# Mixture heads of an eight-core layer kernel: another order of the lead-in, and the scaling of the expert outputs on ScalarE

**Profile.** The page is one execution under the profiler, slowest core; times in us unless marked ns, Lnnn a source line. Parts: engine busy times, 40 slices in busy tenths (PEclk is TensorE's granted clock), DMA queues, the critical chain, the costliest instruction groups (busy, mean ns, idle before and its releaser), DMA issues.

```text
span 277.1 us, 6118 instructions; the slowest of 8 cores (272.7 to 277.1 us)
## 1 busy us (share of the span) xinstructions
PE 238.7 (86%) x2297; PEld 191.0 (69%) x2297; DVE 192.8 (70%) x538; ACT 99.5 (36%) x225; POOL 63.0 (23%) x99
## 2 busy tenths in 40 slices
PE   6599296789984889999999799499799899999994
PEld 2585193679953656677988545277678469999993
DVE  2599999934475597714787927648978448977886
ACT  2445234223132566796231237522424012112220
POOL 2359910050038000001020323348421000000000
PEclk9669869999997799999999959958979999889999
DMA  6699400000000003600000000655796002870000
GB/s 171 202 293 293 176 0 1 2 0 2 0 1 1 2 1 130 237 4 2 0 2 2 0 2 7 248 172 181 247 303 223 0 0 63 275 233 4 0 4 19
DMA packets 6717, 24.28 MB, mean 88 GB/s; under 512 B 1184, under 2 KB 1440, under 8 KB 6176
## 3 DMA queue, kind: packets, MB, share of 16 engines
q1 hardware_dynamic: 6400, 22.40, 25.1%
q10 hardware_dynamic: 288, 1.49, 1.9%
HBM read 23.70 MB, written 0.13 MB: 86 GB/s over the span
## 4 chain that ended last, share of the span: by engine, by line
PE 65%; DVE 23%; issue 4%; ACT 3%; POOL 2%; DMA 1%; POOLq 0%; DVEq 0%; ACTq 0%
PE psum L777 59%; DVE area L1539 4%; DVE area L1489 3%; PE psum L909 2%; DVE area L1701 2%; POOL small_work L1880 2%; PE psum L793 1%; DMA X<-in_x_dram 1%; DVE H L1843 1%; ACT area L707 1%; DVE small_work L1292 1%; PE psum L1021 1%; DVE area L1495 1%; DVE area L1469 1%; DVE X L1611 1%
## 5 line engine op out<-in xcount | busy, mean ns | idle before, releaser
L777 PE MATMUL psum<-area 128*64 128x65 f32 (+7 forms) x1248 | 98.2, 272 | 4.3 <-DVE area L1408 1.4
L777 PEld LDWEIGHTS psum<-area 128*64 128x64 f32 (+5 forms) x1248 | 82.2, 148 | 17.6 <-issue 5.5
L1880 POOL TENSOR_TENSOR small_work<-small_work,pw 128x1 f32<-128x1 f32 (+1 forms) x16 | 9.2, 577 | 113.5 <-DVE small_work L1294 88.9
L1539 DVE TENSOR_REDUCE area<-psum 128x2 f32<-128x512 f32 x32 | 19.8, 674 | 6.7 <-PE psum L777 6.7
L753 ACT ACTIVATE area<-psum 128x128 f32<-128x128 f32 x34 | 9.4, 278 | 36.0 <-PE psum L777 34.8
L707 ACT ACTIVATE area<-psum 128x512 f32<-128x512 f32 x24 | 12.6, 597 | 22.4 <-PE psum L777 22.4
L1701 DVE TENSOR_REDUCE area<-psum 128x2 f32<-128x512 f32 x24 | 15.1, 683 | 5.9 <-PE psum L777 5.8
L620 ACT ACTIVATE area<-psum 128x512 f32<-128x512 f32 x32 | 17.3, 599 | 4.6 <-PE psum L777 4.5
L909 PE MATMUL psum<-identb,area 128*96 128x128 bf16 x128 | 11.9, 255 | 6.5 <-DVE area L1489 6.3
L777 PE MATMUL psum<-AT,w_mamba 128*128 128x128 f32 x128 | 15.8, 278 | 0.8 <-DVE area L1645 0.5
L909 PEld LDWEIGHTS psum<-identb,area 128*96 128x96 bf16 x128 | 10.9, 152 | 8.1 <-DVE area L1489 6.7
(11 more groups left out here) (279 smaller groups left out, 393.7 us busy)
## 6 DMA issues: line engine op xcount, KB each, us to landing
area<-in_experts_dram SPq DMA_DIRECT2D x31, 384.0 KB, 4.4
w_mamba<-in_mamba_dram SPq DMA_DIRECT2D x1, 2816.0 KB, 14.7
w_mamba<-in_mom_dram SPq DMA_DIRECT2D x1, 2440.0 KB, 11.3
w_fexp<-in_fexp_dram SPq DMA_DIRECT2D x1, 2056.0 KB, 22.0
w_w_in<-in_w_in_dram ACTq DMA_DIRECT2D x1, 1288.0 KB, 8.6
w_w_in<-in_experts_dram SPq DMA_DIRECT2D x3, 384.0 KB, 4.4
w_ctx<-in_ctx_dram SPq DMA_DIRECT2D x1, 512.0 KB, 4.9
w_rot<-in_rot_dram SPq DMA_DIRECT2D x1, 512.0 KB, 15.4
```

What stands on the lines that cost most here:

```text
L777: return nc.tensor.matmul(out, lhsT, rhs, start=first, stop=last)
L1539: nc.vector.tensor_reduce(b.MX[:, i, h:h + 2], shaped(K.bank(("xs", i, g, p)), (2, T)), AX.X, ALU.max).then_inc(*K.step("vector", ("x_max" ...
L1880: nc.gpsimd.tensor_tensor(out, base, pw[:, 0:out.shape[-1]], ALU.pow).then_inc(*K.step("pool", name))
```

**Timings so far.**

| what | value |
|---|---|
| median of the runs | 280.16 us (279.39 to 294.85) |
| profiled execution, its own time | 278.87 us |
| its span, slowest core | 277.1 us (cores 272.7 to 277.1) |
| mean granted clock, die 0 and die 1 | 0.913 and 0.920 |
| PE, DVE, ACT, POOL busy | 238.7, 192.8, 99.5, 63.0 us |
| chain that ended last | PE 65%, DVE 23%, issue 4%, ACT 3%, POOL 2% |
| ACT, one activation of 128x128 from PSUM (L753) | 278 ns, x34 |
| DVE, one maximum over 128x512 (L1701) | 683 ns, x24 |
| first and last row maximum of the heads (L1701) begin | 166.6 and 204.6 us |

**Task.**

```python
logits = jnp.einsum('hbtd,dn->hbtn', q, Wgate)
w, idx = jax.lax.top_k(jax.nn.softmax(logits), K)        # then normalised to full[..., R]
rw = full.transpose(3, 1, 2, 0)
mask = (rw != 0)
qe = einsum('hbtd,hde->hbte', q, Wq_exp) * mask          # R experts of each head
ke = einsum('hbtd,hde->hbte', k, Wk_exp) * mask
ve = v * mask
attn = jax.nn.softmax(jnp.einsum('rbqhd,rbkhd->rbhqk', qe, ke) / D ** 0.5, axis=-1)
o = jnp.einsum('rbhqk,rbkhd->rbqhd', attn, ve)
o = jnp.einsum('rbthd,rbth->bthd', o, rw)                # the experts' outputs, scaled and summed
o = o * silu(hidden_states @ Wg)
return o.reshape(b, t, VAL_DIM) @ Wo
```

**Modification.** Six things, of which the diff shows the core. (1) In the lead-in TensorE makes the raw keys of heads 0 to 3 before the queries of heads 0 to 3, then the masks and the first product of head 0; the raw keys and queries of the later heads move behind, into the loop. (2) The first product of head 1 stands between the scores and the shift of head 0. (3) The idle products that keep TensorE active move: 2 before the query projection and 2 before the raw keys, none before head 0's first product (2 before) and its scores (4 before). (4) The rows of the maxima are negated by ScalarE. (5) The scaling of a head's six expert outputs is six ScalarE activations with a scale per row; VectorE forms the scales ("shares"), and sums one head later; the last head stays on VectorE. (6) The routing weights of both row tiles are normalised in one pass, later.

```diff
-WARM = dict(start=12, fT=5, fr=3, aT=1, aem=1, as0=2, at0=4, aoF=4, tT=4,
+WARM = dict(start=12, fT=5, fr=3, aT=1, aq=2, aek=2, aem=1, aoF=4, tT=4,
             tout=3, eT=9, gate_up=3)
 
...
-        b.CO = view(0, 11736, [P, AR])
+        b.CO = [view(0, 12128 + 8 * k, [P, AR]) for k in range(2)]
...
-                sp.wait_ge(*K.ready("vector", ("anm", h)))
+                sp.wait_ge(*K.ready("scalar", ("anm", h)))
...
+                projected("ak", b.AK)
+                yield
                 act.wait_ge(*K.ready("vector", ("a_shifted", i)))
                 nc.scalar.activation(b.r2d[i][1], b.r2d[i][0], ACT.Exp).then_inc(*K.step("scalar", ("a_exp", i)))
-                yield
-                projected("ak", b.AK)
                 if i == NT - 1:
-                    queries_low(0)
                     raw_keys(0)
                     raw_keys(1)
+                    queries_low(0)
+                    raw_keys(2)
+                    raw_keys(3)
+                    queries(0)
                 yield
                 act.wait_ge(*K.ready("tensor", ("av", i)))
                 nc.scalar.copy(b.AV[:, i, :, 0:AV], shaped(K.bank(("av", i)), (AH, AV))).then_inc(
...
                                      K.bank(("at", h, g)), ACT.Exp, scale=AD ** -0.5).then_inc(
                                          *K.step("scalar", ("weights_a", h, g), frees=("at", h, g)))
 
+            def mom_rows_out(h):
+                act.wait_ge(*K.ready("tensor", ("am", h)))
+                if h >= 2:
+                    act.wait_ge(*rows_in(h - 2))
+                nc.scalar.activation(b.ANT[h % 2][:, :], K.bank(("am", h))[0:AR, 0:P], ACT.Copy, scale=-1.0).then_inc(
+                    *K.step("scalar", ("anm", h), frees=("am", h)))
+
+            def mom_scaled(h):
+                act.wait_ge(*K.ready("vector", ("shares", h)))
+                if h >= 1:
+                    act.wait_ge(*K.ready("vector", ("summed", h - 1)))
+                ps = shaped(K.bank(("ao", h))[:, 0:AR * VW], (AR, VW))
+                for r in range(AR):
+                    nc.scalar.activation(b.TMP[:, r, :], ps[:, r, 0:AV], ACT.Copy, scale=b.CO[h % 2][:, r:r + 1]).then_inc(
+                        *K.step("scalar", ("scaled", h) if r == AR - 1 else None, frees=("ao", h)))
+
             def mom_heads():
-                queries(0)
+                mom_rows_out(0)
                 queries_low(1)
                 queries(1)
                 act.wait_ge(*K.ready("tensor", "ag"))
                 nc.scalar.activation(b.AG[:, :], K.bank("ag"), ACT.Tanh, scale=0.5).then_inc(*K.step("scalar", "thag"))
-                raw_keys(2)
-                raw_keys(3)
-                for p in range(2, AH // 2):
-                    queries_low(p)
-                    queries(p)
                 for n in range(AH):
                     for g in range(RH):
                         mom_weights(n, g)
                     if n == 0:
-                        for h in range(HSLOTS, AH):
-                            raw_keys(h)
+                        mom_rows_out(1)
+                        raw_keys(4)
+                        raw_keys(5)
+                        queries_low(2)
+                        queries(2)
+                    if n == 1:
+                        queries_low(3)
+                        queries(3)
+                    if n == 2:
+                        raw_keys(6)
+                        raw_keys(7)
+                    if n + 2 < AH:
+                        mom_rows_out(n + 2)
+                    if n >= 1:
+                        mom_scaled(n - 1)
...
+                stay_warm(ps, "aq", i)
...
+                    mom_raw_keys(0, HSLOTS)
                     mom_queries(0)
-                    mom_raw_keys(0, 2)
+                    mom_masks(0)
                 yield
                 ps = take(("av", i))
                 mm(ps, b.AT[:, 0, own_of(i)], w_av[:, 0, :], True, False)
                 if i == NT - 1:
-                    mom_masks(0)
+                    mom_max(0)
                 mm(ps, b.AT[:, 1, own_of(i)], w_av[:, 1, :], False, True).then_inc(*K.step("tensor", ("av", i)))
 
...
+                if h == 0:
+                    stay_warm(banks[0], "aek")
...
-                if h == 0:
-                    stay_warm(banks[0], "as0")
...
-                if h == 0:
-                    stay_warm(banks[0], "at0")
...
+            def mom_shift(h):
+
                 pe.wait_ge(*rows_in(h))
                 for g in range(RH):
                     r = slice(AD * g, AD * g + 1)
-                    mm(banks[g], onesb[r, :], b.NM[h % HSLOTS][r, :, :].unsqueeze(2).broadcast_to([1, ARP, NT, P]),
+                    mm(K.bank(("at", h, g)), onesb[r, :], b.NM[h % HSLOTS][r, :, :].unsqueeze(2).broadcast_to([1, ARP, NT, P]),
                        False, True).then_inc(*K.step("tensor", ("at", h, g)))
                 K.name_last("tensor", ("at", h))
...
-                mom_max(0)
                 mom_masks(1)
-                ps = take("ag")
+                ps = take("ag", VALUE_BANKS)
                 pe.wait_ge(*K.ready("pool", "own_turned"))
-                times_rows(ps, b.ATO, w_ag).then_inc(*K.step("tensor", "ag"))
+                mm(ps, b.ATO[:, 0, :], w_ag[:, 0, :], True, False)
                 mom_turn_max(0)
-                mom_raw_keys(2, 2)
+                mm(ps, b.ATO[:, 1, :], w_ag[:, 1, :], False, True).then_inc(*K.step("tensor", "ag"))
                 mom_masks(2)
-                mom_queries(HSLOTS)
-                mom_max(1)
                 for n in range(AH):
                     mom_scores(n)
                     if n == 0:
+                        mom_max(1)
+                    mom_shift(n)
+                    if n == 0:
                         mom_turn_max(1)
                         mom_masks(3)
-                        mom_raw_keys(HSLOTS, HSLOTS)
                     if n + 2 < AH:
                         mom_max(n + 2)
-                    if n + HSLOTS < AH:
-                        mom_masks(n + HSLOTS)
+                    if n >= 1 and n + 3 < AH:
+                        mom_masks(n + 3)
+                    if n == 0:
+                        mom_raw_keys(4, 2)
+                        mom_queries(4)
+                    if n == 2:
+                        mom_raw_keys(6, 2)
                     if n >= 1:
                         mom_weigh(n - 1)
...
-                if i == 0:
-                    routed(i)
-
-            def routed(i):
-
...
+            def mom_shares(h):
                 if h >= 2:
-                    dve.wait_ge(*rows_in(h - 2))
-                nc.vector.tensor_scalar(b.ANT[h % 2][:, :], K.bank(("am", h))[0:AR, 0:P], -1.0, None,
-                                        ALU.mult).then_inc(*K.step("vector", ("anm", h), frees=("am", h)))
-
-            def mom_combine(h):
+                    dve.wait_ge(*K.ready("scalar", ("scaled", h - 2)))
                 dve.wait_ge(*K.ready("tensor", ("weighed_a", h)))
                 ps = shaped(K.bank(("ao", h))[:, 0:AR * VW], (AR, VW))
-                chain(nc.vector.reciprocal(b.CO[:, :], ps[:, :, AV]))
-                chain(nc.vector.tensor_tensor(b.CO[:, :], b.CO[:, :], b.RWO[:, h, :], ALU.mult))
-                chain(nc.vector.tensor_tensor(b.TMP[:, :, :], ps[:, :, 0:AV],
-                                              b.CO[:, :].unsqueeze(2).broadcast_to([P, AR, AV]), ALU.mult),
-                      frees=("ao", h))
+                chain(nc.vector.reciprocal(b.CO[h % 2], ps[:, :, AV]))
+                nc.vector.tensor_tensor(b.CO[h % 2], b.CO[h % 2], b.RWO[:, h, :], ALU.mult).then_inc(
+                    *K.step("vector", ("shares", h)))
+
+            def mom_sum(h):
+                if h == AH - 1:
+                    dve.wait_ge(*K.ready("vector", ("shares", h)))
+                    ps = shaped(K.bank(("ao", h))[:, 0:AR * VW], (AR, VW))
+                    chain(nc.vector.tensor_tensor(b.TMP[:, :, :], ps[:, :, 0:AV],
+                                                  b.CO[h % 2].unsqueeze(2).broadcast_to([P, AR, AV]), ALU.mult),
+                          frees=("ao", h))
+                else:
+                    dve.wait_ge(*K.ready("scalar", ("scaled", h)))
                 nc.vector.tensor_reduce(b.AO[:, h * AV:(h + 1) * AV], b.TMP[:, :, :].rearrange("p r c -> p c r"), AX.X,
-                                        ALU.add).then_inc(*K.step("vector"))
+                                        ALU.add).then_inc(*K.step("vector", ("summed", h)))
 
             def mom_heads():
                 mom_keys(0)
                 mom_max(0)
-                mom_rows_out(0)
                 mom_keys(1)
+                mom_keys(2)
+                mom_max(1)
                 dve.wait_ge(*K.ready("scalar", "thag"))
                 nc.vector.scalar_tensor_tensor(out=b.AG[:, :], in0=b.AG[:, :], scalar=1.0, in1=K.bank("ag"),
```

(82 more changed lines are left out.)

**Estimate beforehand.** The prediction took TensorE and VectorE to limit the heads in turns, and TensorE the stages behind. From 280.2 us it took 2.2 (idle), 2.0 (half clock) and 1.5 (earlier head 0), giving 274.5 us, range 270 to 279.

**Outcome.** New time over old: 0.9935, so faster.

The changed kernel takes 279.01 us (median of 20 runs, 277.37 to 280.75) against 280.8 us for the kernel before, run beside it: a ratio of 0.9935, 95% interval 0.9913 to 0.9956. It is faster by 0.65%, within 2%. Forecast were 274.5 us with a range of 270 to 279.

The account below looks back on a forecast made before the run.

Parts of the forecast that it names:

- head 0's maxima come forward: Lead-in of the mixture heads: the new order starts head 0 earlier, estimated to save 1.5 us.
- the 2.2 us of idle time are removed and the clock then does not fall: Lead-in, 176 to 188 us: 2.2 us of TensorE idle time removed, and 4.00 us at half clock become 2.0.
- these two steps together win 5.7 us: Lead-in: 2.2 us idle time, 2.0 us half clock and 1.5 us earlier start of head 0, 5.7 us saved.
- the heads from the third on break even: Mixture heads: VectorE loses 0.56 us of scaling per head, but a new loop takes 4.8 against 4.64; no net gain.
- The loop through ScalarE: Heads: 4.8 us a head; if scaling costs in full, 1.7 a head, 286.4 us; slower by over 2%: chance 0.06.
- the later stages pass the gain on: Stages behind the heads, bound by TensorE: they pass the gain on, with no term of their own.
- the 0.28 that the prediction took as its bound: Scaling on ScalarE in the heads: six activations at most 0.28 us each, 1.7 us a head.

**Why the prediction was wrong.**

The main cause of the outcome, 0.65% instead of 2%: the new order brings the heads forward, but it doesn't end the half clock of TensorE in the heads, it moves it. Its pauses on TensorE take the clock to 1.2 GHz in front of dense work. (In the kernel before half clock stands behind pauses too, from 172 us on, but there they were not filled.) Between 155 and 217 us a core stands at half clock for 15.8 us before the change and for 17.5 after it (means of the eight cores). It is shown by filling the pauses: with 19 idle products at two places, and nothing else changed but that two PSUM banks are taken earlier for them, that time is 0.8 us, and the same kernel went from a ratio of 0.9935 to 0.9736 (0.9663 to 0.981).

- **That head 0's maxima come forward** was right, and was undersized. I estimated 1.5 us; they are turned 3.2 us earlier (165.8 to 162.6 us, medians of the cores), by the order and by the clock, which from 156 to 164 us stands at 1.00 on all eight cores, where it had been down to 0.50 on four. How much is due to which was not run apart.
- **That the 2.2 us of idle time are removed and the clock then does not fall** is the step that failed. It was to save 4.2 us (2.2 of waiting and 2.0 of half clock) between the turn of head 0's maxima and that of head 3's; it saved 2.0 (18.6 to 16.6 us, medians of the cores), and with the pauses filled it is 12.3 us, a saving of 6.3. The idle time moved, from 172 to 180 us to 164 to 168 us, where TensorE is busy 2.37 of 4 us: 0.71 us of waiting for the rows of head 0's maxima, 0.92 us for VectorE's maxima of head 1. The change had also taken out the six idle products ahead of head 0's first product and scores. All eight cores are at or near 0.50 from 168 to 176 us and come back between 178 and 181 us; the 24 products of the later heads' keys and queries, which the new order puts there, take 3.85 us, against 2.24 us with the pause filled. I read one core's half-clock stretch as tied to its pause, and did not look for what pause the new order would make. I also counted 4 us of it, where that core stands at half clock for 10.2 us, from 179 to 189 us. The Trainium skill, "TensorE: Matmul & The Clock Gate", Part 1, states that a gate sets this clock by how busy TensorE has been recently; the trace agrees: filled from 2.37 to 4.00 busy of 4 us, the clock behind stayed at 1.00.
- **That these two steps together win 5.7 us** came true by luck. Head 3's turn is 5.5 us earlier (184.5 to 179.0 us), as the start won 1.7 us more than forecast and the stretch from head 0 to head 3 some 2 us less.
- **That the heads from the third on break even**, with VectorE relieved and the scaling queued on ScalarE, failed too, by 4.0 us, and this term is where the forecast sum misses the measured time: with it 274.5 us becomes 278.5. From head 3's turn to head 7's it is 18.3 us before and 22.3 after, medians of the cores. Head 4's turn takes 3.0 us longer (4.9 to 7.9). Two things stand in it: the raw keys of heads 6 and 7, and a pause with half clock behind it (2.50 of 4 us busy, then at or near 0.50 on seven cores). With the clock held up by the idle products it still takes 6.4 us, so 1.5 us of the 3.0 are the clock's; that the rest is due to the keys moved there is argued and was not run apart. Over heads 3 to 7 the clock has 2.4 of the 4.0 us (22.3 to 19.9).
- **The loop through ScalarE** (shares, scaling, first exponential, masks, product with the values) exists: put into the kernel before alone, the scaling costs 1.1% (0.77% to 1.43%), with a wait of 1.72 us ahead of the masks and half clock behind it; about 1.6 us of it lie in the heads. But it does not set the changed kernel's time, which is that of the slowest core. With the scaling put back on VectorE the changed kernel kept its ratio (0.9924 against 0.9935), and with the clock held up too (0.9713 against 0.9736, each within 1%). On the mean core it may cost: with the scaling put back the eight cores take 271.7 us in the mean (ten executions), and 274.8 with the scaling on ScalarE (twenty, beside which the kernel before was 0.5% slower); that leaves some 0.6%, by my estimate. Nor does the relief of VectorE bring anything that shows: the turns of heads 4 to 7 take 13.4 us before, 13.5 after the change with the clock held up.
- **That the later stages pass the gain on** held: from the last product with the values to the end it is 63.9 us before, 63.6 after the change and 63.2 with both pauses filled (medians of the cores).

The metric hides part of it: it is the slowest of eight cores, and a fall of the clock that only some cores suffer counts in full. With the scaling put back on VectorE the mean of the cores was 271.7 us where the kernel before beside it had 275.6, 1.4% less, while the slowest core came down by 0.6%, from 277.6 to 276.0.

Open: how much of the first pause's cost comes from the idle products that the change took out of this place, and how much from the order, was not run apart. Nor was the kernel before with its own pauses filled, so that it isn't known how much the new order is worth once the clock stays up in both.

**What to carry to other kernels.**

When a change shortens the waits of TensorE, list the pauses that remain and the work that stands behind each: where the clock fell in a pause, the 24 products behind it took 3.85 us and not 2.24. Where a wait can't be removed, idle products into a free bank are cheap: 19 of them brought 2% here. A forecast should also be checked at points on the way, and not only at the end: here two errors had cancelled at head 3, and a third showed behind it. With several cores, compare clocks and spans of all of them, for the slowest one hides what the others gained.

**What the runs showed of the hardware.**

- No long gap was needed for the clock to fall: in the changed kernel the waits of TensorE before 168 us were 0.71 and 0.92 us (slowest core), with products between them, and it was busy 2.29 to 2.40 of the 4 us on the eight cores. All eight fell to 0.50.
- The same program in one run kept its clock on one core, from 180 us on, and lost it for some 20 us on another, with spans 9.5 us apart (267.1 and 276.6 us), though no core waits for another.
- A ScalarE activation of 128x64 with a scale per row lasts 323 ns in the mean, but six in a row take 1.34 us, as they overlap: 223 ns each, under the 0.28 that the prediction took as its bound.
